# Casting and zeroing PSUM one bank at a time in the counting stage of a graph network kernel

## The chip, the cores and the metric

The kernel runs on one core of one Trainium2 chip. The metric is the device time of a run in microseconds; the profile shows one execution, with time counted from its first instruction.

## The reference, cut to what matters

Two residual graph blocks over 3125 nodes of 128 features and 50,000 edges, whose targets are sorted. The first block is three steps of a normalised adjacency between two small matrix products, the second a relational layer with 64 edge types from 16 bases.

```python
h = relu(layernorm(x))
x = x + gnn0(h, edge_index=[src, dst])   # 3 x segment_sum(cur[dst] * dis[src] * dis[dst], src)
h = relu(layernorm(x))
x = x + relu(segment_sum((h_all[src, etypes]) * norm, dst) + h_bias + h @ loop_weight)
```

The degrees that normalise the adjacency, and the adjacency itself, are counts of edges between node pairs. The kernel counts them on the chip.

## The kernel before, in words

The kernel first sorts out tables of the edges, then **counts**, then multiplies (three layers with the counted matrix), then gathers and sums per edge. The edit lies in the counting stage alone.

*Counting.* Edges are sorted by target and lie in 391 tiles of 128. The 3125 target nodes are cut into 200 windows of 16 nodes (`WIN`), eight windows (`WPG`) to a group of 128 nodes, 25 groups (`NG`). Each pair of a tile and a window that it touches is one matmul of TensorE (L1110): two one-hot matrices made by VectorE (L820 five pairs at once, L825 one pair) give the counts of the window's 16 nodes against all source nodes, 128 partitions by 400 columns (`LO`), added into one PSUM bank. There are 590 such pairs (`S`) in 59 turns of ten (`U`). Targets crowd at low node numbers, so the first windows take many pairs and the last ones about two.

Six PSUM banks (`CRING`) take the windows in turn. A half turn of five pairs waits, ahead of its first matmul, for its one-hots (`oh_ready`) and for the bank of its last window (`slots_free`). One-hots lie in three half-turn buffers, so VectorE waits in turn for `pairs_done` of two halves before.

*Taking the counts out.* ScalarE waits until the matmuls of two neighbouring windows are done (`pairs_done` against a table of ends, `tab_end`), casts both banks to bf16 in `stage` (L1382), waits for its own cast, writes zeros over both banks (L1384) and adds 2 to `slots_free`. `stage` has eight rows of 400 columns, one a window, so a group fills it; ahead of each pair ScalarE waits until the two transfers that left those rows a group earlier have landed (`ct_in`). Four pairs make a group; at its start ScalarE loads four ends into registers. The loop runs over three groups in each turn.

*On to the matrix.* SyncE waits for each pair's cast (`staged`) and issues two transfers of 100 KB (L476) from `stage` into `CT`, the counted matrix in SBUF. Late in the stage TensorE adds column sums of finished groups (L1149) between turns. The last of these gives the degrees; VectorE then scales the features (L880 to L898), and the first layer's matmuls (L1207) start. VectorE also finishes edge coefficients in the first 49 turns, with GpSimd loading and storing.

*Names in the change.* `STAGES` is `WPG // 2` = 4, `NW` 200. `tab_end` is made once by VectorE (L749) from the ends of all windows, one in two. L1444 and L1447 are ScalarE's copy and zeroing in a later stage, one bank of 256 columns at a time, with a signal of 1.

Of the kernel before, what the change touches and what calls it, by code (L numbers as in the profile page):

```python
# [33 lines left out]
I32 = mybir.dt.int32  # L34
I16 = mybir.dt.int16
U16 = mybir.dt.uint16
ALU = mybir.AluOpType
ACT = mybir.ActivationFunctionType
AX = mybir.AxisListType
ds = bass.ds  # L40

P = 128
# [15 lines left out]
WPG = P // WIN  # L58
STAGES = WPG // 2
NW = NG * WPG  # L60
HI = P // WIN
LO = NPAD // HI
S = NT + NW - 1
# [9 lines left out]
CRING = 6  # L73
# [28 lines left out]
MASK = (1 << BASE) - 1  # L102
# [59 lines left out]
def build(nc, x, src, dst, etype, norm, W_in, b_in, W_out, b_out, weight, w_comp, h_bias, loop_w, out):  # L162
    assert TURNS * U == S
    ctx = ExitStack()
    with ctx:
        def sb(name, shape, dt):
            return ctx.enter_context(nc.sbuf_tensor(name, shape, dt))

        def sem(name):
            return ctx.enter_context(nc.semaphore(name))  # L170
# [12 lines left out]
        stage = sb("stage", [P, WPG, LO], BF16)  # L183
        keys = sb("keys", [P, 2 * S], F32)
        key2, loP = keys[:, 0:S].bitcast(I16), keys[:, S:2 * S]
        tab_count = sb("tab_count", [1, TURNS, ROW], I32)
        tab_end = sb("tab_end", [1, NW // 2], I32)
        dlP = sb("dlP", [P, S], F32)
        src_col = sb("src_col", [P, NT], I32)
        iota16 = sb("iota16", [P, LO], I16)  # L190
# [2 lines left out]
        zeros = sb("zeros", [P, LO], F32)  # L193
# [30 lines left out]
        ps = ctx.enter_context(nc.psum_tensor("ps", [P, 8, 512], F32))  # L224
# [69 lines left out]
        def rows_at(flat):  # L294

            ws, ts = flat[:, 0:S // 2].bitcast(I16), flat[:, S // 2:S // 2 + TURNS]
            ends = flat[:, S // 2 + TURNS:S // 2 + TURNS + NW + 1]
            return ws, ts, ends, flat[:, ROWS - NT:ROWS]

        rows = carve(ROWS)  # L300
        ws_s, ts_last, end_f, tile_f = rows_at(rows)
# [81 lines left out]
        slots_free = sem("slots_free")  # L383
        oh_ready = sem("oh_ready")
        pairs_done = sem("pairs_done")
        staged = sem("staged")
        ct_in = [sem(f"ct_in{r}") for r in range(STAGES)]
# [53 lines left out]
        def _(sp):  # L441
# [29 lines left out]
            def rows_out(first, last):  # L471
                with sp.Fori(first, last) as g:
                    for j in range(WPG):
                        if j % 2 == 0:
                            sp.wait_ge(staged, g * STAGES + (j // 2 + 1))
                        sp.dma_start(CT[WIN * j:WIN * (j + 1), ds(g, 1), :].rearrange("d a (h l) -> d (a h) l", h=HI),  # L476
                                     stage[:, j, :]).then_inc(ct_in[j // 2], 16)

            rows_out(0, TAIL_H)
            sp.wait_ge(hadded, H_TURNS)  # L480
            sp.wait_ge(rows_st, 16)
            rows_out(TAIL_H, NG)

            sp.wait_ge(deg_cut, 1)
# [197 lines left out]
        def _(dve):  # L682
            count = [0]

            def step(ins, wait=True):

                count[0] += 1
                ins.then_inc(dve_c, 1)
                if wait:
                    dve.wait_ge(dve_c, count[0])  # L690
# [38 lines left out]
            for c in range(TC):  # L729
# [16 lines left out]
                                          ALU.mult, ALU.add))  # L746
            step(dve.tensor_single_scalar(tab_count[:, :, 0:2], words[0:1, :].rearrange("p (c i) -> p c i", i=2),
                                          float(CRING << FREE_SHIFT), ALU.add), False)
            step(dve.tensor_single_scalar(tab_end[:], end_f[0:1, 1:].rearrange("p (w k) -> p w k", k=2)[:, :, 1], 1.0, ALU.add))  # L749
            dve.sem_inc(counts_made, 1)  # L750


# [99 lines left out]
            first = HALVES + 2  # L852
# [11 lines left out]
            with dve.Fori(peeled, (CT_TURNS - first) // HALVES) as q:  # L864
                for j in range(HALVES):
                    phase = (first + j) % HALVES
# [463 lines left out]
        def _(act):  # L1330
# [37 lines left out]
                word = act.snap(wreg[j // 2], min_val=1, max_val=S * (MASK + 2))  # L1368
                return (word >> BASE) & MASK if j % 2 else word & MASK

            last_ends = [act.alloc_register(f"last_end{i}") for i in range(STAGES)]
            pair_end = act.alloc_register("pair_end")

            def copy_windows(g, phase, first=False):
                act.load(last_ends, tab_end[0:1, slice(0, STAGES) if first else ds(g * STAGES, STAGES)])
                for i in range(STAGES):
                    act.reg_alu(pair_end, last_ends[i], MASK, ALU.bitwise_and)
                    act.wait_ge(pairs_done, act.snap(pair_end, min_val=1, max_val=S))
                    if not first:
                        act.wait_ge(ct_in[i], g * 32)  # L1380
                    bank = (phase * WPG + 2 * i) % CRING
                    act.copy(stage[:, 2 * i:2 * i + 2, :], ps[:, bank:bank + 2, 0:LO]).then_inc(staged, 1)  # L1382
                    act.wait_ge(staged, g * STAGES + (i + 1))
                    act.copy(ps[:, bank:bank + 2, 0:LO], zeros[:].unsqueeze(1).broadcast_to([P, 2, LO])).then_inc(slots_free, 2)  # L1384

            copy_windows(0, 0, first=True)
            act.addr_align(BLOCK, offset=0, max_nops=0)
            assert (NG - 1) % 3 == 0 and 3 * WPG % CRING == 0
            with act.Fori(0, (NG - 1) // 3) as q:
                for j in range(1, 4):  # L1390
                    copy_windows(q * 3 + j, j)
# [109 lines left out]
```

## Time and profile before

| what | value |
|---|---|
| three runs | 961.57, 965.45, 965.59 us, median 965.45 |
| the profiled execution | span 966.7 us from first to last instruction |
| TensorE busy | 782.1 us (81%) |
| VectorE busy | 700.6 us (72%) |
| ScalarE busy | 375.4 us (39%) |
| GpSimd busy | 487.1 us (50%) |
| counting, first cast to end of last zeroing | 52.30 to 275.88 us |

Busy time is the union of an engine's instructions; waits, register work and issues are not in it. A share is a mean over stages that are bound by different engines. PE is TensorE, PEld its weight loads, DVE VectorE, ACT ScalarE, POOL GpSimd, SP SyncE; a q behind a name is that engine's sequencer.

### The profile page before, as it was taken

The numbers are of one execution on the slowest core, as the hardware profiler recorded it, in microseconds if no ns is written. First come the engines' busy times: TensorE is split into PE (matmuls) and PEld (weight loads), VectorE is DVE, ScalarE is ACT, GpSimd is POOL, SyncE is SP. The second block draws the span as 40 slices with busy tenths as digits, with TensorE's granted clock in tenths as the row PEclk, the third lists the DMA queues.
The fourth block names the chain that finished last, engine by engine and source line by source line (L and its number), as shares of the span: only waits on it lengthen the run. The fifth ranks groups of instructions, "written<-read, shape, count | busy, mean of one in ns | idle before, by whom it ended". The sixth has DMA issues, their size and how long they took to land.

```text
span 966.7 us, 27297 instructions
## 1 busy us (share of the span) xinstructions
PE 782.1 (81%) x5970; PEld 583.7 (60%) x5975; DVE 700.6 (72%) x2326; ACT 375.4 (39%) x810; POOL 487.1 (50%) x609
## 2 busy tenths in 40 slices
PE   4687667788769999996189889989888888888877
PEld 3254333345449999995167667667666666655545
DVE  7899999977735544355167777776778878878885
ACT  5654678978930000023054444433433332222100
POOL 2135433320038200101677777777777777777772
PEclk9799999977869999998589999999999999999999
DMA  4133456974420000125922112211111222211113
GB/s 126 32 93 105 126 147 154 158 147 116 114 52 2 2 1 1 34 61 152 320 56 53 53 52 53 53 52 52 54 52 52 55 52 52 54 52 52 53 53 89
DMA packets 64859, 73.38 MB, mean 76 GB/s; under 512 B 12805, under 2 KB 53180, under 8 KB 64670
## 3 DMA queue, kind: packets, MB, share of 16 engines
q1 hardware_dynamic: 48366, 37.31, 15.2%
q0 software_dynamic: 16432, 35.29, 14.2%
q8 instruction: 34, 0.56, 0.3%
q14 instruction: 27, 0.22, 0.1%
HBM read 43.85 MB, written 8.22 MB: 54 GB/s over the span
## 4 chain that ended last, share of the span: by engine, by line
PE 38%; DVE 22%; issue 13%; DVEq 8%; DMA 8%; POOL 7%; ACT 3%; SPq 1%; POOLq 0%; ACTq 0%
PE ps L1207 16%; PE ps L1284 13%; POOL CT L665 7%; DVE ohbuf L825 5%; DVE CT L969 5%; DMA CT<-h_dram,src_col 5%; PE ps L1110 5%; DVE CT L972 3%; DVEq L972 3%; DVE u L825 3%; PE ps L1263 2%; DVEq L128 2%; DMA CT<-stage 2%; DVEq L969 2%; DVE ohbuf L820 2%
## 5 line engine op out<-in xcount | busy, mean ns | idle before, releaser
L665 POOL DMA_INDIRECT CT<-h_dram,src_col x391 | 370.2, 947 | 125.6 <-issue 104.3
L1284 PE MATMUL ps<-CT 128*128 128x256 f32 x1180 | 302.5, 405 | 64.0 <-DVE CT L969 33.0
L1284 PEld LDWEIGHTS ps<-CT 128*128 128x128 f32 x1180 | 203.1, 191 | 157.6 <-issue 140.9
L972 DVE SCALAR_TENSOR_TENSOR CT<-ps,dlP,CT 128x256 f32<-128x256 f32 x580 | 279.7, 482 | 4.4
L969 DVE COPY CT<-CT 128x128 f32 x590 | 147.8, 250 | 123.9 <-PE ps L1284 61.9
L1444 ACT COPY CT<-ps 128x256 f32<-128x256 f32 x200 | 77.7, 388 | 305.3 <-PE ps L1284 302.0
L1110 PE MATMUL ps<-ohbuf 128*128 128x400 bf16 x395 | 105.4, 377 | 36.6 <-DVE ohbuf L825 17.0
L1207 PE MATMUL ps<-u,CT 128*128 128x192 bf16 x1250 | 105.0, 247 | 1.5 <-DVEq L934 0.9
L1207 PEld LDWEIGHTS ps<-u,CT 128*128 128x128 bf16 x1250 | 103.0, 98 | 2.8 <-DVEq L898 1.2
L1382 ACT CAST stage<-ps 128x800 bf16<-128x800 f32 x100 | 82.3, 823 | 52.1 <-PE ps L1110 48.1
L1263 PE MATMUL ps<-CT 128*128 x800 | 95.8, 278 | 6.8 <-ACT CT L1444 4.6
L1263 PEld LDWEIGHTS ps<-CT 128*128 128x128 f32 x800 | 91.2, 192 | 16.5 <-issue 16.5
L576 POOL DMA_DIRECT2D u<-types_dram x49 | 32.1, 660 | 134.0 <-PE ps L1122 115.8
L825 DVE TENSOR_SCALAR ohbuf<-iota,keys 128x400 bf16<-128x400 int16 x395 | 99.1, 320 | 0.0
L1110 PEld LDWEIGHTS ps<-ohbuf 128*128 128x128 bf16 x395 | 39.7, 101 | 86.7 <-issue 63.0
L1384 ACT COPY ps<-zeros 128x800 f32<-128x800 f32 x100 | 83.0, 830 | 8.7
L1447 ACT COPY ps<-zeros 128x256 f32<-128x256 f32 x200 | 75.3, 376 | 6.4
L1110 PE MATMUL ps<-u 128*128 128x400 bf16 x195 | 51.1, 367 | 28.3 <-DVE ohbuf L825 13.7
L652 POOL TENSOR_TENSOR ohbuf<-ohbuf,keys 128x640 f32<-128x640 f32 (+2 forms) x6 | 7.8, 1312 | 127.0 <-DMA ohbuf<-x 127.0
L1403 ACT ACTIVATE keys<-ps 128x256 f32<-128x256 f32 (+1 forms) x6 | 2.2, 366 | 158.4 <-PE ps L1181 158.4
L931 DVE COPY stage<-ps 128x320 f32<-128x320 f32 (+2 forms) x18 | 7.8, 436 | 61.0 <-PE ps L1207 60.4
L1207 PE MATMUL ps<-ohbuf,CT 128*128 128x192 bf16 x625 | 51.7, 246 | 0.0
(187 smaller groups left out, 663.0 us busy)
## 6 DMA issues: line engine op xcount, KB each, us to landing
CT<-stage SPq DMA_DIRECT2D x200, 100.0 KB, 3.3
u<-types_dram POOLq DMA_DIRECT2D x49, 128.0 KB, 3.5
CT<-h_dram,src_col POOLq DMA_INDIRECT x391, 2.5
coef_dram<-coef_out POOLq DMA_DIRECT2D x49, 64.0 KB, 3.7
CT<-coef_dram SPq DMA_DIRECT2D x1, 3048.0 KB, 12.8
out<-CT SPq DMA_DIRECT2D x4, 256.0 KB
ohbuf<-x SPq DMA_DIRECT2D x3, 320.0 KB, 4.4
x_dram<-ohbuf SPq DMA_DIRECT2D x3, 320.0 KB, 2.4
```

The costliest lines, as they stand in the source:

```text
L665: pool.indirect_dma_start(out=gring[:, (j + 1) % GRING, :], out_offset=None, in_=h2_dram, in_offset=bass.IndirectOffsetOnAxis(ap=src_col[: ...
L825: dve.tensor_scalar(ohB[h][:, u % HU, :], iota16[:], loP[:, col], None, ALU.is_equal).then_inc(oh_ready, 1)
L969: dve.tensor_copy(gpair[:, u:u + 1, :], gring[:, ds(pairs.place(total, GRING), 1), :]).then_inc(pair_in, 1)
L972: dve.scalar_tensor_tensor(kpair[:, u, :, :], nodes.unsqueeze(1).broadcast_to([P, BASES, WIN]), dl, coef_flat[:, ds(tiles * -BASES + NT * ...
L1110: pe.matmul(bank_of(word, u % HU), ohA[h][:, u % HU, :], ohB[h][:, u % HU, :], start=False, stop=True, skip_group_check=True).then_inc(pai ...
L1207: ins = pe.matmul(psf[:, at:at + PART], CT[:, k, m * P:(m + 1) * P], u[:, k, :], start=(k == 0 and not onto_zeros), stop=(k == NG - 1), sk ...
L1263: pe.matmul(bank, wrel[:, b, :], rows, start=(b == 0), stop=False)
L1284: pe.matmul(ps[:, ds(summed.place(counts[u][0], RING), 1), 0:WIN * BASES], gpair[:, u, :], kpair[:, u, :, :].rearrange("p b d -> p (b d)") ...
L1382: act.copy(stage[:, 2 * i:2 * i + 2, :], ps[:, bank:bank + 2, 0:LO]).then_inc(staged, 1)
L1384: act.copy(ps[:, bank:bank + 2, 0:LO], zeros[:].unsqueeze(1).broadcast_to([P, 2, LO])).then_inc(slots_free, 2)
L1444: act.copy(zsb[:, half, :, j * WIN:(j + 1) * WIN], ps[:, bank, 0:WIN * BASES].rearrange("p (b d) -> p b d", b=BASES)).then_inc(zcopied, 1)
L1447: act.copy(ps[:, bank, 0:WIN * BASES], zeros[:, 0:WIN * BASES]).then_inc(slots2, 1)
```

## The change

ScalarE takes the counts out window by window: it waits for one window's matmuls, casts one bank (400 columns), waits for that cast, zeroes the bank and adds 1 to `slots_free`; eight times a group where it was four times with two banks. `tab_end` holds all 200 ends, and eight are loaded a group. The wait on `ct_in` stays at the first window of each two. SyncE waits for `staged` ahead of every transfer, in place of every second one.

```diff
-        tab_end = sb("tab_end", [1, NW // 2], I32)
+        tab_end = sb("tab_end", [1, NW], I32)
...
                     for j in range(WPG):
-                        if j % 2 == 0:
-                            sp.wait_ge(staged, g * STAGES + (j // 2 + 1))
+                        sp.wait_ge(staged, g * WPG + (j + 1))
                         sp.dma_start(CT[WIN * j:WIN * (j + 1), ds(g, 1), :].rearrange("d a (h l) -> d (a h) l", h=HI),
                                      stage[:, j, :]).then_inc(ct_in[j // 2], 16)
...
-            step(dve.tensor_single_scalar(tab_end[:], end_f[0:1, 1:].rearrange("p (w k) -> p w k", k=2)[:, :, 1], 1.0, ALU.add))
+            step(dve.tensor_single_scalar(tab_end[:], end_f[0:1, 1:], 1.0, ALU.add))
...
             def copy_windows(g, phase, first=False):
-                act.load(last_ends, tab_end[0:1, slice(0, STAGES) if first else ds(g * STAGES, STAGES)])
-                for i in range(STAGES):
-                    act.reg_alu(pair_end, last_ends[i], MASK, ALU.bitwise_and)
-                    act.wait_ge(pairs_done, act.snap(pair_end, min_val=1, max_val=S))
-                    if not first:
-                        act.wait_ge(ct_in[i], g * 32)
-                    bank = (phase * WPG + 2 * i) % CRING
-                    act.copy(stage[:, 2 * i:2 * i + 2, :], ps[:, bank:bank + 2, 0:LO]).then_inc(staged, 1)
-                    act.wait_ge(staged, g * STAGES + (i + 1))
-                    act.copy(ps[:, bank:bank + 2, 0:LO], zeros[:].unsqueeze(1).broadcast_to([P, 2, LO])).then_inc(slots_free, 2)
+                act.load(last_ends, tab_end[0:1, slice(0, WPG) if first else ds(g * WPG, WPG)])
+                for j in range(WPG):
+                    act.reg_alu(last_end, last_ends[j], MASK, ALU.bitwise_and)
+                    act.wait_ge(pairs_done, act.snap(last_end, min_val=1, max_val=S))
+                    if j % 2 == 0 and not first:
+                        act.wait_ge(ct_in[j // 2], g * 32)
+                    bank = ps[:, (phase * WPG + j) % CRING, 0:LO]
+                    act.copy(stage[:, j, :], bank).then_inc(staged, 1)
+                    act.wait_ge(staged, g * WPG + (j + 1))
+                    act.copy(bank, zeros[:]).then_inc(slots_free, 1)
```

## Rows read from the trace of the kernel before

**Rows 1.** The page's head: span, busy time and share of each engine.

```profile
span 966.7 us, 27297 instructions
PE 782.1 (81%) x5970; PEld 583.7 (60%) x5975; DVE 700.6 (72%) x2326; ACT 375.4 (39%) x810; POOL 487.1 (50%) x609
```

**Rows 2.** ScalarE's groups by shape: count, busy us, mean ns, idle us before.

```profile
L1384 ACT COPY ps<-zeros 128x800 f32<-128x800 f32 x100 | 83.0, 830 | 8.7
L1382 ACT CAST stage<-ps 128x800 bf16<-128x800 f32 x100 | 82.3, 823 | 52.1 <-PE ps L1110 48.1 <-DMA CT<-stage 3.3
...
L1447 ACT COPY ps<-zeros 128x256 f32<-128x256 f32 x200 | 75.3, 376 | 6.4
...
L1343 ACT CAST src_col<-ps 128x391 int32<-128x391 f32 x1 | 0.5, 477 | 0.0
...
L1349 ACT COPY norm_col<-ps 128x392 f32<-128x392 f32 x1 | 0.5, 461 | 0.0
```

**Rows 3.** Windows between group starts: length, busy PE, PEld, DVE, ACT, POOL, clock, DMA.

```profile
52.30:136.45 84.15, 61.77 (x532) 35.68 (x531) 84.15 (x321) 46.11 (x57) 37.73 (x44) 1.00 0.43 117
136.45:168.33 31.88, 22.17 (x193) 11.20 (x193) 30.05 (x116) 26.05 (x32) 10.56 (x16) 0.95 0.67 154
168.33:206.58 38.25, 27.61 (x281) 14.86 (x279) 34.48 (x133) 32.39 (x42) 11.79 (x19) 0.89 1.00 156
206.58:268.27 61.69, 51.38 (x633) 30.05 (x632) 44.36 (x163) 51.76 (x64) 4.38 (x8) 0.75 0.47 121
```

**Rows 4.** ScalarE's timeline, group 11 and its end: start us, length us, instruction.

```profile
170.07 0.83 ACT L1382 CAST stage<-ps 128x800 bf16<-128x800 f32 x1
170.99 0.83 ACT L1384 COPY ps<-zeros 128x800 f32<-128x800 f32 x1
171.75 0.82 ACT L1382 CAST stage<-ps 128x800 bf16<-128x800 f32 x1
...
174.33 0.83 ACT L1384 COPY ps<-zeros 128x800 f32<-128x800 f32 x1
175.16 0.82 ACT L1382 CAST stage<-ps 128x800 bf16<-128x800 f32 x1
```

**Rows 5.** Waits: groups 7 to 15, then 16 to 23: us, times, longest.

```profile
PE ps L1110 <- ACT ps L1384: 6.4, 10, 1.6
...
ACT stage L1382 <- DMA CT<-stage: 3.3, 5, 1.7
...
ACT stage L1382 <- PE ps L1110: 6.4, 11, 1.0
...
PE ps L1110 <- ACT ps L1384: 1.7, 2, 1.1
```

**Rows 6.** ScalarE's timeline in the later stage, 256 columns at a time.

```profile
523.94 0.39 ACT L1444 COPY CT<-ps 128x256 f32<-128x256 f32 x1
...
524.74 0.39 ACT L1444 COPY CT<-ps 128x256 f32<-128x256 f32 x1
```

**Rows 7.** ScalarE's timeline: the first cast of group 9.

```profile
152.78 0.82 ACT L1382 CAST stage<-ps 128x800 bf16<-128x800 f32 x1 [1.28 <-PE ps L1110]
```

**Rows 8.** The chain that ended last, from the last cast to the first layer.

```profile
274.14 0.83 ACT stage L1382
...
275.08 0.57 SPq L476
...
275.78 2.84 DMA CT<-stage
...
278.76 0.82 PE ps L1149 x25
...
283.28 1.55 DVE u L897
```

**Rows 9.** VectorE's line that makes the table of ends.

```profile
L749 DVE TENSOR_SCALAR tab_end<-CT x1: 303/303/303, 18.7 to 18.7; 1x100 int32<-1x100 f32 x1
```

More of the change, by code:

```diff
@@ L1369, in window_end @@
                 return (word >> BASE) & MASK if j % 2 else word & MASK
-            last_ends = [act.alloc_register(f"last_end{i}") for i in range(STAGES)]
-            pair_end = act.alloc_register("pair_end")
+            last_ends = [act.alloc_register(f"last_end{i}") for i in range(WPG)]
+            last_end = act.alloc_register("last_end")
             def copy_windows(g, phase, first=False):
-                act.load(last_ends, tab_end[0:1, slice(0, STAGES) if first else ds(g * STAGES, STAGES)])
-                for i in range(STAGES):
-                    act.reg_alu(pair_end, last_ends[i], MASK, ALU.bitwise_and)
-                    act.wait_ge(pairs_done, act.snap(pair_end, min_val=1, max_val=S))
-                    if not first:
-                        act.wait_ge(ct_in[i], g * 32)
-                    bank = (phase * WPG + 2 * i) % CRING
-                    act.copy(stage[:, 2 * i:2 * i + 2, :], ps[:, bank:bank + 2, 0:LO]).then_inc(staged, 1)
-                    act.wait_ge(staged, g * STAGES + (i + 1))
-                    act.copy(ps[:, bank:bank + 2, 0:LO], zeros[:].unsqueeze(1).broadcast_to([P, 2, LO])).then_inc(slots_free, 2)
+                act.load(last_ends, tab_end[0:1, slice(0, WPG) if first else ds(g * WPG, WPG)])
[8 more added lines that the diff above has]
+                    act.copy(bank, zeros[:]).then_inc(slots_free, 1)
             copy_windows(0, 0, first=True)
```

## The prediction

> **What bounds the kernel now.** I read the page's head first: 966.7 us, no engine above 81% [rows 1]. A mean over stages decides nothing, so I looked for the stage that the edit touches. ScalarE's groups by shape show it: 100 casts of two banks (L1382, 823 ns) and 100 zeroings (L1384, 830 ns), all in the counting stage [rows 2]. Its timeline gives the start of each group of 128 nodes (four pairs of banks, 25 groups numbered 0 to 24): the first at 52.30 us, the last at 268.27 us. Cutting the stage there, I asked for the busy time of each engine [rows 3]; divided by the groups in it:
>
> - Groups 0 to 6: 84.15 us, 12.0 a group. VectorE is busy without a break (84.15 of 84.15), ScalarE 46.11. One-hot building bounds; ScalarE's slack hides the edit.
> - Groups 7 to 10: 7.97 a group; VectorE 7.5, ScalarE 6.5, TensorE 5.5.
> - Groups 11 to 15: 7.65 a group; VectorE 6.9, ScalarE 6.5, the DMA share at 1.00.
> - Groups 16 to 23: 7.71 a group; VectorE 5.5, TensorE 6.4, ScalarE 6.5. No engine is full; they wait for each other through six banks and three halves of one-hots.
>
> As the windows of 16 nodes hold fewer edges, VectorE's and TensorE's work per group falls, while ScalarE's is fixed at four pairs. From group 7 on, ScalarE is close enough to be the bound. That is the stretch to price.
>
> **ScalarE's cycle before.** In an undisturbed stretch a cast starts at 170.07, its zeroing at 170.99, the next cast at 171.75 [rows 4]: 1.68 us for a pair, made of 823 ns, a gap of 0.09, 830 ns, less 0.07 by which the next cast overlaps the zeroing. Four pairs are 6.7. At a group's first pair the registers are reloaded: zeroing at 174.33, cast at 175.16, so 0.83 between the starts where 0.76 is usual. The best group takes 6.83 (168.33 to 175.16 [rows 3, 4]), so groups 16 to 23 hold 0.88 each in which ScalarE waits. The waits of that stretch say on whom: 6.4 us on TensorE's matmuls, while TensorE waits only 1.7 us on ScalarE [rows 5].
>
> **What the edit does to the cycle.** Two instructions of 800 columns become four of 400.
>
> *Duration of one.* No 400-wide instruction with these operands is in the trace. Between 256 columns (376 ns, L1447) and 800 (830 ns, L1384) a column costs 454 / 544 = 0.835 ns, which leaves 163 ns that do not scale [rows 2]. Interpolated, a zeroing of 400 is 376 + 144 x 0.835 = 496 ns and a cast 823 - 400 x 0.835 = 489. Two nearer rows are cheaper: 391 columns cast from PSUM in 477 ns (L1343), 392 copied in 461 (L1349); eight or nine columns more make 485 and 468 [rows 2]. I take 488 for both, between the two.
>
> *Gaps.* Cast to zeroing was 8.7 us over 100, or 87 ns; in the later stage, where zeroing signals 1 and not 2 as in the new code, L1447's is 6.4 over 200, or 32 ns [rows 2]. The edit turns the signal from 2 to 1, so I take 32. Zeroing to next cast: the overlap of 0.07. A window is then 488 + 32 + 488 - 70 = 938, say 0.94 us. The bounds: 0.80, the cycle of the 256-wide copies when nothing holds them (523.94 to 524.74 [rows 6]), and 1.02, with 496 and 489 and no overlap. A pair of windows costs 1.88 where it cost 1.68: the fixed part is paid twice, less the better gap. Eight windows make 7.52.
>
> Rows 2 give 163 ns for the part that does not scale. The Trainium skill ("ScalarE: Activation LUTs", section "What ACT_TABLE_LOAD costs") speaks against the split in the same way: 186 ns plus 0.833 ns a column for an ACTIVATE with immediate operands, about 93 ns of overlap back to back. By it a window is an estimated 2 x 519 - 93 = 945 ns; the sum at the end would grow by about 1 us.
>
> *Group boundary.* Before, the reload of registers was nearly covered by the 830 ns zeroing. The path from the zeroing's start to the next cast's took 0.83 with the reload [rows 4]. After a zeroing of 488 the engine is ready at 0.42, so 0.41 of that path comes into the open; I take 0.42 a group. That the load fetches eight words and not four I cost at nothing. Without a wait a group is then 7.52 + 0.42 = 7.94 us, above every other engine's need from group 7 on.
>
> *Waits left.* Between none and the 0.88 of now. With ScalarE the most loaded, TensorE should wait for it and not the reverse, and a bank comes free on its own after 0.94 instead of with its neighbour after 1.68; but halves of five matmuls and the column sums still arrive in lumps. I take 0.25, nearer to none. So a group takes 8.19.
>
> **The sum.** The last group starts no earlier than any group's present start plus 8.19 for each one after it: from group 7, 136.45 + 17 x 8.19 = 275.7; from group 9, 152.78 + 15 x 8.19 = 275.6; from group 16, 206.58 + 8 x 8.19 = 272.1 [rows 3, 7]. The largest counts: 275.7 against 268.27, plus 7.4. Within the last group, first cast's start to last cast's end: 7 x 0.94 + 0.488 = 7.07, against 274.97 - 268.27 = 6.70, plus 0.37. Then the last rows leave: before, the second DMA of the last pair was issued 0.70 after the first (275.08 and 275.78 on the chain [rows 8]); now the first has left a window earlier, so minus 0.70 [rows 8]. In all 7.4 + 0.37 - 0.70 = 7.1 us. After that the chain is serial: the transfer of 2.84 us, the last column sums, VectorE's scaling, the first layer's matmuls [rows 8]; nothing there can take the shift back.
>
> *Costed at nothing.* The table of ends grows from 100 to 200 entries on one partition; the 100-entry form took 303 ns [rows 9], and it is written once, so at most 0.1 us. SyncE waits once per transfer: one issue took 0.70 [rows 8], below 0.94; uncovered, it would put 0.70 x 8 = 5.6 a group, still less than ScalarE's. The wait for the stage's old rows stays one per two windows; the DMA stalls of groups 7 to 15 (3.3 us in five [rows 5]) come with slower production and should shrink; they are in the 0.25. TensorE ran at a mean granted clock of 0.75 in groups 16 to 23, a mixture of its two levels; were all of it at the lower one and all of its 6.4 us bound by the clock, a group would need 6.4 x 0.75 / 0.5 = 9.6 and TensorE would set the pace. The same work over a longer time gives no reason for so complete a fall, so I add nothing and leave it to the high end.
>
> The span of 966.7 is one profiled execution; the three timed runs have a median of 965.45. I add the 7.1 to the median: 972.5.
>
> **Rivals.**
>
> *No measurable change: the slack takes it.* The same cycle with all waits gone: 7.94 a group. From group 7, 136.45 + 17 x 7.94 = 271.4, plus 3.2; with the same 0.37 and 0.70, plus 2.8 us: 968.3. For it: ScalarE stands idle 131.8 - 110.2 = 21.6 us over groups 7 to 23 [rows 3], and the extra work there is about 17 x 1.1 = 19. Against it: 5.9 of the idle time is the 87 ns gap, already in the cycle, and an engine filled to the last tenth needs neighbours that never come late. Within 0.5% (4.8 us, about what a measurement here can tell from no change) it decides as long as a group stays under 8.04.
>
> *Faster: release of single banks undoes the lockstep.* If TensorE now waits mostly because a bank is freed only with its neighbour, the loop shortens in groups 11 to 23. Should a window also cost only the 0.80 of rows 6, a group would be 6.82: groups 11 to 15 fall to VectorE's 34.5, groups 16 to 23 to 54.6, together minus 10.9 us: 954.6. For it: TensorE waits 6.4 us on zeroing in groups 7 to 15 [rows 5]. Against: the 391-wide row alone forbids 0.80, and to gain 4.8 us a group must stay below 7.4, a window below 0.87 with no wait left.
>
> *Much slower: all waits stay.* 7.94 + 0.88 = 8.82; from group 7, 286.4, plus 17.8 us: 983.2. For it: TensorE's lumps are unchanged. Against: TensorE would have more time to run ahead.
>
> **How the numbers follow.** Forecast 0.57; no change 0.32; much slower 0.06; faster 0.05. So slower by over 0.5% 0.63, within 0.32, faster 0.05. The range: the low end from the cheapest of the near rows without a wait, 8 x (468 + 32 + 468 - 70) ns + 0.42 = 7.6 a group, by which no start moves and the 0.37 and 0.70 remain, 965, less 1 us as the three runs spread over 4: 964; the high end from 8.6 (the window of 1.02 without a wait, or 0.94 with three quarters of today's waits): 136.45 + 17 x 8.6 = 282.7, plus 14: 980.
>
> **What would show it.** L1382 and L1384's successors: 200 each, 488 ns (468 to 496); a gap of about 32 ns; first cast at about 52.3; group 7 still starting near 136; groups 8 to 23 near 8.2; ScalarE over 90% busy from 150 to 280 us; TensorE's waits on zeroing grown from 8 us; last cast ending near 282; later stages shifted, unchanged in length. I am wrong if a window costs 0.87 or less, if groups 16 to 23 stay at 7.7 with TensorE the one waited for, or if a later stage absorbs the shift.

## The result and the profile after

| | before | changed | ratio, 95% interval |
|---|---|---|---|
| first comparison, medians | 965.52 us (4 runs) | 977.10 us (4 runs) | 1.0123 (1.0100 to 1.0147) |
| repeated, medians | 966.75 us (29 runs) | 977.09 us (6 runs) | 1.0105 (1.0088 to 1.0121) |

The change is slower by 1.05 to 1.2%, some 10 to 12 us. Forecast was 972.5, plus 7.1, in a range of 964 to 980: the way and the stage were right, the size was low by a third or somewhat more.

The windows of the changed kernel between the starts of groups 0, 7, 11, 16 and 24, with the columns of [rows 3]:

```profile
52.24:135.89 83.65, 61.42 (x530) 35.43 (x529) 83.65 (x318) 53.86 (x113) 33.68 (x44) 1.00 0.47 118
135.89:169.29 33.40, 22.36 (x197) 11.41 (x196) 32.39 (x126) 29.71 (x64) 9.77 (x18) 1.00 0.60 151
169.29:210.64 41.35, 29.42 (x326) 16.24 (x326) 34.96 (x131) 37.05 (x80) 10.92 (x19) 0.88 0.56 144
210.64:276.39 65.75, 53.18 (x582) 28.68 (x581) 43.45 (x159) 59.28 (x129) 3.37 (x6) 0.69 0.43 111
```

Groups 0 to 6 take no longer than before (83.65 against 84.15). From there every stretch is longer: 33.40 against 31.88, 41.35 against 38.25, 65.75 against 61.69. Group 24 starts at 276.39, 8.1 us later than in the first trace of before. ScalarE is busy for 89 to 90% of the last three stretches, where it had been for 82 to 85%.

ScalarE's groups by shape, against [rows 2], and the load of the ends on its sequencer (min, median and max ns; the first of the two load lines is the changed kernel's, the second that of before):

```profile
L1383 ACT COPY ps<-zeros 128x400 f32<-128x400 f32 x200 | 99.3, 497 | 6.3
L1381 ACT CAST stage<-ps 128x400 bf16<-128x400 f32 x200 | 97.5, 488 | 38.2 <-PE ps L1109 36.3 <-issue 1.5
```

```profile
L1374 ACTq TENSOR_LOAD <-tab_end x25: 546/637/837, 47.8 to 275.5; - x25
```

```profile
L1375 ACTq TENSOR_LOAD <-tab_end x25: 306/322/687, 47.8 to 266.6; - x25
```

A cast takes 488 ns and a zeroing 497, with a gap of 6.3 us over 200, or 32 ns: as costed. The load of eight ends takes twice as long as that of four: 637 ns against 322 in the median. ScalarE's timeline shows where that falls, here from the last two windows of group 19 to the first of group 20:

```profile
241.06 0.49 ACT L1381 CAST stage<-ps 128x400 bf16<-128x400 f32 x1
241.57 0.50 ACT L1383 COPY ps<-zeros 128x400 f32<-128x400 f32 x1
242.00 0.49 ACT L1381 CAST stage<-ps 128x400 bf16<-128x400 f32 x1
242.52 0.50 ACT L1383 COPY ps<-zeros 128x400 f32<-128x400 f32 x1
243.61 0.49 ACT L1381 CAST stage<-ps 128x400 bf16<-128x400 f32 x1 [0.59 <-PE ps L1109]
```

Inside a group one cast follows the other after 0.94 to 0.96 us. From group 8 on that holds in every group of this trace: ScalarE waits for nobody within a group. At the group's start the step is 1.61 us (242.00 to 243.61; 1.40 to 1.83 over these groups). The bracket puts the idle 0.59 us down to TensorE's matmul, because that is the semaphore the cast waits on. The chain that ended last, at the start of group 24, shows what in truth ended last:

```profile
275.40 0.06 ACT ps L1383
275.46 0.03 issue
275.49 0.66 ACTq L1374
276.15 0.03 issue
276.18 0.04 ACTq L1376
...
276.39 0.50 ACT stage L1381
```

Zeroing starts at 275.40, then come 0.66 us of loading, then register work, and the cast at 276.39. The zeroing itself ends at 275.90, so it covers half of the way. Before, a zeroing of 830 ns covered nearly all of the way with a load of four ([rows 4]).

The waits, for the same two stretches as [rows 5], groups 7 to 15 and then 16 to 23:

```profile
PE ps L1109 <- ACT ps L1383: 8.0, 11, 1.3
...
ACT stage L1381 <- PE ps L1109: 4.6, 8, 0.8
...
PE ps L1109 <- ACT ps L1383: 6.6, 12, 1.4
...
ACT stage L1381 <- PE ps L1109: 4.7, 8, 0.8
```

TensorE's waits on zeroing have grown from 6.4 + 1.7 to 8.0 + 6.6 us. ScalarE's on TensorE seem to remain, 4.7 us in groups 16 to 23; but they are eight in eight groups, one at each start, and by the timeline no step inside a group is long: they are the load under a wrong name. ScalarE's waits on transfers (3.3 us before) are gone.

The end of the stage, against [rows 8]:

```profile
283.04 0.50 ACT stage L1381
...
283.55 0.05 SPq L475
283.64 2.71 DMA CT<-stage
286.48 0.82 PE ps L1148 x25
290.92 1.56 DVE u L896
292.58 2.48 PE ps L1206 x28
```

The last transfer now leaves 0.1 us after the last cast, not behind another one. The first layer starts at 292.58, against 284.94 in the first trace of before; from there to its last matmul it is 162.0 us in both (the changed kernel first, then before):

```profile
L1206 PE MATMUL ps<-u,CT x1250: 246/246/257, 292.6 to 454.6; 128*128 128x192 bf16 x179
```

```profile
L1207 PE MATMUL ps<-u,CT x1250: 245/247/257, 284.9 to 446.9; 128*128 128x192 bf16 x179
```

### The profile page after: what moved, and what is told of

It reads as the page before. It is cut to its first block, busy times and chain, and to the rows that moved or that the text cites. A ratio compares the mean times of both kernels' runs of the same rounds, so it can differ in the third digit from the quotient of the medians.

```text
span 973.8 us, 27797 instructions
## 1 busy us (share of the span) xinstructions
PE 786.3 (81%) x5974; PEld 583.3 (60%) x5975; DVE 702.0 (72%) x2326; ACT 400.0 (41%) x1010; POOL 480.2 (49%) x609
## 4 chain that ended last, share of the span: by engine, by line
PE 34%; DVE 21%; issue 15%; DVEq 9%; POOL 8%; ACT 6%; DMA 4%; ACTq 1%; SPq 1%; POOLq 0%
PE ps L1206 16%; PE ps L1283 10%; POOL CT L664 8%; DVE CT L968 5%; DVE ohbuf L824 5%; PE ps L1109 4%; ACT stage L1381 4%; DMA CT<-h_dram,src_col 3%; DVE CT L971 3%; DVEq L971 3%; PE ps L1262 3%; DVEq L128 3%; DVE u L824 2%; DVEq L968 2%; DVE ohbuf L819 1%
## 5 line engine op out<-in xcount | busy, mean ns | idle before, releaser
L1381 ACT CAST stage<-ps 128x400 bf16<-128x400 f32 x200 | 97.5, 488 | 38.2 <-PE ps L1109 36.3
L1383 ACT COPY ps<-zeros 128x400 f32<-128x400 f32 x200 | 99.3, 497 | 6.3
L1109 PE MATMUL ps<-u 128*128 128x400 bf16 x195 | 53.3, 384 | 28.4 <-DVE ohbuf L824 12.3
L1109 PEld LDWEIGHTS ps<-u 128*128 128x128 bf16 x195 | 19.7, 101 | 54.0 <-issue 42.3
```

What stands on the lines that cost most here:

```text
L1109: pe.matmul(bank_of(word, u % HU), ohA[h][:, u % HU, :], ohB[h][:, u % HU, :], start=False, stop=True, skip_group_check=True).then_inc(pai ...
L1381: act.copy(stage[:, j, :], bank).then_inc(staged, 1)
L1383: act.copy(bank, zeros[:]).then_inc(slots_free, 1)
```

## The experiments

Theory A is the prediction's: ScalarE's own cycle, window by window with the load at each group's start, sets the pace from group 7 on. Rival C: TensorE's and VectorE's lumps pace the groups, and ScalarE only looks full. Rival B: a later stage lost time too. Starts are read from each run's own trace.

| kernel | group 16 starts | group 24 starts | first layer | median us | ratio to before (95%) |
|---|---|---|---|---|---|
| before, first trace | 206.58 | 268.27 | 284.94 | 965.52 | |
| before, second trace | 207.34 | 266.28 | 282.82 | 965.52 (one run) | |
| changed, first trace | 210.64 | 276.39 | 292.58 | 977.10 | 1.0123 (1.0100 to 1.0147) |
| e1 changed again | 211.01 | 276.60 | 292.75 | 977.09 | 1.0105 (1.0088 to 1.0121) |
| e2 ends early | 205.66 | 266.79 | 283.06 | 967.15 | 1.0009 (0.9997 to 1.0020) |
| e3 zero pairs | 204.46 | 264.10 | 279.99 | 965.59 | 0.9992 (0.9978 to 1.0006) |
| e4 cast pairs | 205.17 | 263.71 | 280.29 | 964.39 | 0.9975 (0.9961 to 0.9990) |
| e6 four at start | 208.14 | 271.53 | 287.72 | 970.65 | 1.0051 (1.0035 to 1.0067) |
| e7 SyncE by pairs | 211.62 | 277.14 | 294.17 | 977.57 | 1.0125 (1.0104 to 1.0145) |
| e8 cast pairs, ends early | 205.51 | 264.73 | 281.32 | 964.04 | 0.9981 (0.9968 to 0.9994) |

e1 to e4 shared runs of before with a median of 966.75 us, e6 to e8 such with 965.58.

**e1, the changed kernel again, no edit.**

> The changed kernel once more, for a closer ratio and a second trace, as the two profiled spans differ by 7.1 us and the medians of the timed runs by 11.6. Theory A (ScalarE paces the groups from 7 on; every other stage keeps its length): first-layer start again about 292.6 us, 7.6 later than before, and a time 7 to 9 us above before; the rest of the 11.6 is spread between runs. Rival B (a later stage also became longer): 11 to 12 us above before, with 3 to 4 us of it behind the start of the first layer.

Plus 10.3 us by medians, between the two expectations. The first layer starts at 292.75, within 0.2 of the first trace. So the changed kernel repeats itself well; what differed was the trace of before (e5).

**e5, the kernel before again, no edit.**

> The kernel before, unchanged, for a second trace. In the first one the first layer started at 284.94 us and the span was 966.7, while the changed kernel's two traces agree within 0.2 us on that start. If the kernel before varies in the counting stage, where engines wait for each other, the start should lie elsewhere, 282 to 285; if it varies behind it, the start is again 284.9 and the length from there differs.

The first layer starts at 282.82, 2.1 us sooner than in the first trace, and group 24 at 266.28 in place of 268.27. From the first layer to the end of the span it is 681.2 us in this one and 681.8 in the first (spans 964.0 and 966.7). So the kernel before varies in counting, where its engines wait for each other; the changed one, where ScalarE alone sets the pace, does not in the two traces that there are of each. This execution's time was 965.52, 1.5 above its span; by the same distance the first trace's was an estimated 968.2, near the top of the 29 runs of before (963.88 to 969.17). Against the second trace the changed kernel's first layer is 9.8 to 9.9 us later, which agrees with the 8.5 to 11.7 of the repeat. Behind the first layer's start the changed kernel's two traces have 681.2 and 681.7 us, as before: rival B's extra 3 to 4 us are not there.

**e2, the next ends loaded early, in halves.**

```diff
-                act.load(last_ends, tab_end[0:1, slice(0, WPG) if first else ds(g * WPG, WPG)])
+                if first:
+                    act.load(last_ends[0:STAGES], tab_end[0:1, 0:STAGES])
...
                     act.copy(stage[:, j, :], bank).then_inc(staged, 1)
+                    if j in (1, 5):
+                        n = g * WPG + (j + 3)
+                        act.load(last_ends[(j + 3) % WPG:(j + 3) % WPG + STAGES], tab_end[0:1, slice(n, n + STAGES) if first else ds(n, STAGES)])
```

The table has four entries more for the load ahead of the end.

> The changed kernel, but a group's ends are loaded in two halves of four words, each while ScalarE waits for a cast (after the casts of windows 1 and 5), so no load stands at the group's start. Theory A: a group is eight windows of 0.95 and a little at the loop's turn, 7.6 to 7.7 us where the changed kernel has 8.24; the last cast ends 8 to 10 us sooner, time 967 to 969. Rival C (TensorE's lumps pace the groups and ScalarE only looks full): the time freed at the group's start comes back as waits on L1109, groups stay at 8.1 to 8.2, time 975 to 977.

967.15 us: the whole loss is gone but 0.1%, which is not clear of nothing. The group's start on ScalarE's timeline in e2 (at 228.63 the loop turns, at 236.23 it doesn't):

```profile
228.01 0.50 ACT L1388 COPY ps<-zeros 128x400 f32<-128x400 f32 x1
228.63 0.49 ACT L1383 CAST stage<-ps 128x400 bf16<-128x400 f32 x1
...
235.80 0.50 ACT L1388 COPY ps<-zeros 128x400 f32<-128x400 f32 x1
236.23 0.49 ACT L1383 CAST stage<-ps 128x400 bf16<-128x400 f32 x1
```

The start of a group has become a step like any other, 0.43 us after the zeroing's start, and 0.62 where the loop turns. A group is 7.59 us, or 7.78 with the turn. ScalarE's waits on TensorE did not come back (the trace has none of ScalarE's from 205.66 to 266.79): rival C falls. As e2 keeps the split, the larger table and SyncE's waits, none of these is the loss. The split by itself, 400 columns at a time with every fixed cost paid twice, costs the kernel as a whole nothing that can be measured; it fills the time that ScalarE had spent waiting, 7.6 us a group for itself where the best group of before took 6.83.

**e6, four ends at the start, four early.**

```diff
-                act.load(last_ends, tab_end[0:1, slice(0, WPG) if first else ds(g * WPG, WPG)])
+                act.load(last_ends[0:STAGES], tab_end[0:1, slice(0, STAGES) if first else ds(g * WPG, STAGES)])
...
                     act.copy(stage[:, j, :], bank).then_inc(staged, 1)
+                    if j == 1:
+                        n = g * WPG + STAGES
+                        act.load(last_ends[STAGES:], tab_end[0:1, slice(n, n + STAGES) if first else ds(n, STAGES)])
```

> The changed kernel, but only four ends are loaded at a group's start; the other four are loaded while ScalarE waits for the cast of window 1. Prices the step that the prediction put at nothing, eight words against four. If the load of eight is what made the group's start dearer (0.64 us against 0.32): 8.0 us a group where the changed kernel has 8.24, time 3 to 4 us less than the changed kernel's 977, 973 to 974. If the count of words does not matter: 8.2 a group, 977.

970.65 us, a larger gain than expected: against e1 it is 5.2 us by the ratios to before (1.0105 and 1.0051), 5.0 by the start of the first layer and 6.4 by medians, whose own runs of before differ by 1.2. The two loads of e6, at the group's start and early, are both back at four words' price:

```profile
L1374 ACTq TENSOR_LOAD <-tab_end x25: 306/311/510, 47.9 to 271.0; - x25
...
L1384 ACTq TENSOR_LOAD <-tab_end x25: 306/311/542, 53.0 to 272.3; - x25
```

and a group start costs 0.64 us from zeroing to cast (here 247.09 to 247.73), where the changed kernel had 1.09 in the start shown above (242.52 to 243.61):

```profile
247.09 0.50 ACT L1386 COPY ps<-zeros 128x400 f32<-128x400 f32 x1
247.73 0.49 ACT L1381 CAST stage<-ps 128x400 bf16<-128x400 f32 x1
```

At the starts of groups 7 to 24 the median of this step is 0.99 in the changed kernel's first trace, 0.65 in e6 and 0.43 in e2 where the loop doesn't turn, and 1.24, 0.99 and 0.62 where it does. So the loss of 10 us divides into 5 to 6 for a load of eight words in place of four, and 3.5 to 4.7 (e2 to e6: medians 3.5, ratios 4.1, first layer 4.7) for a load of four that stands bare.

**e3, casts bank by bank, zeroing by pairs.**

```diff
-                    act.wait_ge(staged, g * WPG + (j + 1))
-                    act.copy(bank, zeros[:]).then_inc(slots_free, 1)
+                    if j % 2:
+                        act.wait_ge(staged, g * WPG + (j + 1))
+                        low = (phase * WPG + j - 1) % CRING
+                        act.copy(ps[:, low:low + 2, 0:LO], zeros[:].unsqueeze(1).broadcast_to([P, 2, LO])).then_inc(slots_free, 2)
```

> The changed kernel with the casts bank by bank, but both banks of a pair zeroed by one instruction of 800 columns with a signal of 2. Theory A: a pair is 0.42 + 0.49 + 0.09 + 0.76 = 1.76 us, and the 830 ns zeroing covers most of the load again, so ScalarE alone needs 7.3 a group; some waits return, groups at 7.5 to 7.8, time 964 to 969. Rival C (single release of banks or of transfers matters, not the count of instructions): the late groups change by less than 0.2 from 8.24, time 974 to 977.

965.59 us, as theory A had it. It still loads eight words at each start (545/559/907 ns), but behind a zeroing of 830 ns. Groups 16 to 23 take 59.6 us, 7.46 each, just below the 7.5 to 7.8 expected.

**e4, casts by pairs, zeroing bank by bank.**

```diff
-                    act.copy(ps[:, bank:bank + 2, 0:LO], zeros[:].unsqueeze(1).broadcast_to([P, 2, LO])).then_inc(slots_free, 2)
+                    for b in (bank, bank + 1):
+                        act.copy(ps[:, b, 0:LO], zeros[:]).then_inc(slots_free, 1)
```

> The kernel before with only the zeroing split: one cast of both banks, then two zeroings of 400 columns that each signal 1. Theory A: a pair is 0.82 + 0.03 + 0.43 + 0.43 = 1.72 us; a load of four words stands uncovered by 0.4 at the group's start, 7.3 a group for ScalarE alone; each bank is free sooner, so fewer waits, groups at 7.5 to 7.7, time 963 to 968. Rival C: if the lockstep of pairs was what cost 0.88 a group before, groups fall to 7.3 and the time to 960; if two zeroings are as dear as the whole change, 975 to 977.

964.39 us, faster than before by 0.25% (0.1 to 0.4). Its pair takes 1.71 us undisturbed, hardly more than the 1.68 of before: the first zeroing follows the cast by 32 ns where it was 87 (the two zeroings stand as one piece of 0.92 us here):

```profile
240.02 0.82 ACT L1382 CAST stage<-ps 128x800 bf16<-128x800 f32 x1
240.87 0.92 ACT L1385 COPY ps<-zeros 128x400 f32<-128x400 f32 x2
241.73 0.82 ACT L1382 CAST stage<-ps 128x800 bf16<-128x800 f32 x1
```

The cast at 241.73 opens group 21, so the load of four ends lies in that step and adds nothing: behind two zeroings it was covered, and the 0.4 us that the expectation put down for it did not show. Groups 16 to 23 take 58.5 us, 7.3 a group, which was rival C's figure, but not with its time of 960. The two traces of before have 61.7 and 58.9: with that variation, the trace does not prove where the 2.4 us came from, the medians show only that they came.

**e7, SyncE's part undone.**

```diff
-                        sp.wait_ge(staged, g * WPG + (j + 1))
+                        if j % 2 == 0:
+                            sp.wait_ge(staged, g * WPG + (j + 2))
```

> The changed kernel with SyncE's part undone: it waits once for two casts and then issues both transfers. If SyncE's waits are covered, as costed: only the end moves, the last transfer 0.7 us later, 977 to 978. If a wait per transfer delays the transfers and through them the casts: below 975.

977.57 us, no better: SyncE's waits per transfer cost nothing. Groups take 8.19 (16 to 23), as in the changed kernel. From group 24's start to the first layer it is 17.0 us where the changed kernel has 16.2: the gain that was forecast for the end, 0.7, is in the traces.

**e8, e4 with the next four ends loaded early.** The edit of e2, on e4's code, with all four ends loaded after the last cast of a group.

> One cast of both banks, two zeroings of one bank each, and the next group's four ends loaded while ScalarE waits for the last cast of a group. If ScalarE still paced the groups with the split zeroing: 6.9 a group for ScalarE alone, groups 16 to 23 at 7.0 to 7.2 where e4 has 7.3, time 961 to 963. If the others set the pace by then: no change against e4, 964 to 965.

964.04 us, the same as e4 within the intervals, and 0.19% (0.06 to 0.32) faster than before. The load was already covered in e4, so there was little to gain. The best groups take 6.83, which is four undisturbed pairs, as e4's best group does; groups 14 to 18 take 7.6 to 8.3, with waits of ScalarE in each. e4 and e8 are the two kernels that beat both versions, by a quarter of a per cent; between them nothing is decided.

## Why the prediction was right or wrong, point by point

- **Stage and bound.** Right: groups 0 to 6 unchanged, group 7 still starting at 135.89, ScalarE the pace from there; within a group it never waits from group 8 on.
- **Cost of a window.** Right: 0.95 us measured, 0.94 forecast; 488 and 497 ns against 488 each, the gap 32 ns. The estimate of 945 ns worked out from the Trainium skill ("ScalarE: Activation LUTs", section "What ACT_TABLE_LOAD costs") lies nearest in its sum. Its parts don't agree with this trace: 519 ns an instruction against 488 and 497, 93 ns of overlap against some 70, and no gap of 32 ns; that they make up for each other is luck.
- **Group boundary.** This step failed, in the sentence "That the load fetches eight words and not four I cost at nothing". The load took 637 ns and not 322, so a group's start cost on average 0.64 us beyond a window (group 8 to 24: 131.88 / 16 = 8.24, less 8 x 0.95), not 0.42. e6 shows it alone: with four words the groups 8 to 23 are 7.97, 0.37 beyond eight windows, which the 0.42 had about right, and 5 to 6 us are won back. A part of the 0.64 is the loop's turn, 0.25 more at every third group, which the forecast has no term for.
- **Waits left.** Wrong in the other direction: 0.25 a group forecast, none found. TensorE is busy 6.6 us a group (53.18 over eight) and VectorE 5.4; against ScalarE's 8.2 that is slack enough to take all its waits, and in e2 it still is at 7.6 to 7.8. That the two misses nearly cancel in the group, 8.24 measured and 8.19 forecast, is luck.
- **The sum.** Group 24 was to start at 275.7 and did at 276.4 and 276.6. The first layer was to start 7.1 us later than in the first trace of before and started 7.6 and 7.8 later. What made the time too low is mostly the base: the 7.1 was worked out against the one trace that lay before it, whose group 24 started at 268.27 and whose time was an estimated 968.2, and then added to a median of 965.45. Added to 968.2 it gives 975.3; the changed kernel's two traced executions took 975.41 and 975.95. The second trace of before has group 24 at 266.28; against that, the measured 276.5 is 10.2 us later, which the timing agrees with. Why the traced executions of the changed kernel lie 1.1 to 1.7 below its median no trace shows.
- **Costed at nothing.** SyncE's waits (e7) and the larger table (245 ns for 200 entries, 303 for 100 before) cost nothing, as said. TensorE's granted clock fell from 0.75 to 0.69 in groups 16 to 23 without setting the pace.
- **Rivals.** "The slack takes it" was wrong for the change as made, but it is what e2 does: with the load hidden, 7.69 a group and no measurable loss. "Release of single banks" gains nothing in e2, which casts and frees bank by bank; e4, which frees bank by bank after a common cast, gains 0.25%, and that the release is the cause is not shown. "All waits stay" is out: none is left.
- **Later stages.** Right: shifted, the first layer's length unchanged at 162.0 us, and from its start to the end 681.2 and 681.7 us where the two traces of before have 681.8 and 681.2.

## What to carry to other kernels

When an instruction is cut in half, look at what its length was hiding: here the sequencer's load of loop registers had lain under an 830 ns zeroing. The doubled fixed costs used up ScalarE's slack; the load, now bare, came on top and was the loss: with it hidden (e2, e3) no loss was left. Put such loads where the engine waits anyway, a step or two ahead of use. A forecast made against one trace of a kernel whose engines wait for each other carries that trace's luck, here 2 us; the bound engine's own cycle is the steadier base.

## What the runs showed of the hardware that was not expected

A register load of eight contiguous words on ScalarE took at least 537 ns in the four traces that have one (medians 559 to 640), one of four at least 304 in the six that do (medians 311 to 377); changed kernel and e6 have them in the same place and from the same table, 546 against 306. It isn't the count of words alone: TensorE's load of two words took at least 532 ns in the same trace (L1094, 40 times). What decides between the two prices was not tried.

An instruction that adds 2 to a semaphore stood 87 ns behind the cast it waits for (before, and e3 with 8.7 us over 100); one that adds 1 stood 32 ns behind (changed kernel, 6.3 over 200; e4, 3.2 over 100 first zeroings). In the chain of before the sequencer has a piece for that wait between the two (269.13, L1383), in that of the changed kernel it has none. The first kind also covers two banks and the second one; which of the two differences decides was not tried.
